# Where VectorE loads the tile numbers in the weighted sums of a graph attention layer

**Profile.** One profiled execution on the slowest core, in us unless ns is written; L12 is line 12 of the kernel. 1 busy time (PEld: TensorE's weight loads), 2 busy tenths in 40 slices (PEclk: granted clock), 3 DMA queues, 4 the chain that ended last, 5 costly groups with the idle time before them and its releaser, 6 DMA issues. The chain is left out here.

```text
span 5507.0 us, 68392 instructions
## 1 busy us (share of the span) xinstructions
PE 4188.6 (76%) x19994; PEld 3157.8 (57%) x19994; DVE 2366.0 (43%) x4715; ACT 1183.2 (21%) x2721; POOL 2134.7 (39%) x2064
## 2 busy tenths in 40 slices
PE   5899955654745776899976999766569999665689
PEld 2566634433643554799976888444447677444455
DVE  4688885557335444366555000322223222222253
ACT  1233320001221000223322444200004333000032
POOL 0577745445256776000010111377750000577710
PEclk9899978886778999999986999568889999778788
DMA  2699954321563333110012999233340000233300
GB/s 75 219 286 287 296 173 130 127 84 45 155 196 104 103 103 102 72 35 7 7 57 78 335 323 307 72 101 102 103 120 1 1 1 15 84 103 103 97 20 15
DMA packets 375626, 639.13 MB, mean 116 GB/s; under 512 B 73045, under 2 KB 269816, under 8 KB 375168
## 3 DMA queue, kind: packets, MB, share of 16 engines
q1 hardware_dynamic: 275006, 342.72, 18.9%
q0 software_dynamic: 100288, 292.14, 18.0%
HBM read 526.12 MB, written 108.57 MB: 115 GB/s over the span
## 5 line engine op out<-in xcount | busy, mean ns | idle before, releaser
L2451 POOL DMA_INDIRECT gathered_rows<-k_table,index x1176 | 1155.8, 983 | 1073.4 <-ACT index L2440 716.0
L2537 PE MATMUL sum_ps<-gathered_rows,hit 128*125 (+1 forms) x3328 | 984.7, 451 | 661.7 <-SPq L2457 430.6
L2537 PEld LDWEIGHTS sum_ps<-gathered_rows,hit 128*125 128x125 f32 (+1 forms) x3328 | 703.3, 221 | 942.8 <-issue 827.4
L96 POOL DMA_INDIRECT rows_all<-kv_table,src_of_visit x416 | 436.6, 1049 | 221.9 <-issue 111.8
L2521 DVE TENSOR_TENSOR node_sums<-node_sums,sum_ps 125x256 f32 x244 | 102.8, 421 | 770.6 <-PE sum_ps L2537 770.6
L1045 PE MATMUL ps_sum<-summand,hit 128*125 128x261 f32 x832 | 259.7, 465 | 180.6 <-DVE odd_sums L1006 162.3
L2440 ACT ACTIVATE index<-src_of_chunk 128x4 int32<-128x4 int32 x294 | 59.2, 205 | 1417.2 <-DMA gathered_rows<-k_table,index 1382.1
L1045 PEld LDWEIGHTS ps_sum<-summand,hit 128*125 128x125 f32 x832 | 176.1, 222 | 264.1 <-issue 232.3
L776 PE MATMUL ps_q<-q,hit_t 125*128 x832 | 294.8, 437 | 22.4 <-issue 20.6
L993 POOL TENSOR_TENSOR summand<-v_rows,scores 128x1024 f32<-128x1024 f32 x104 | 213.2, 2052 | 208.5 <-PE ps_sum L1045 198.3
L2745 PE MATMUL qk_ps<-window_sums,composed 128*128 128x126 f32 (+1 forms) x2400 | 292.1, 279 | 0.0
(11 more groups left out here) (483 smaller groups left out, 6735.4 us busy)
## 6 DMA issues: line engine op xcount, KB each, us to landing
w<-in_L_ffn_W SPq DMA_DIRECT2D x112, 1024.0 KB
v_kept<-rows_all SPq DMA_DIRECT2D x104, 512.0 KB, 5.0
v_rows<-v_kept SPq DMA_DIRECT2D x104, 512.0 KB, 3.6
gathered_rows<-k_table,index POOLq DMA_INDIRECT x1176, 2.7
w<-in_L_ffn_w SPq DMA_DIRECT2D x64, 256.0 KB, 3.8
b<-in_L_ffn_b SPq DMA_DIRECT2D x88, 128.0 KB, 4.6
y_slots<-y SPq DMA_DIRECT2D x32, 256.0 KB, 4.6
y_slots<-y SPq DMA_DIRECT2D x56, 128.0 KB
```

The costliest lines, as they stand in the source:

```text
L96: pool.indirect_dma_start(env.ring[:, k % KEPT_RING, i, :], None, env.kv_table, bass.IndirectOffsetOnAxis(env.src_of_visit[:, k * VB + i:k ...
L2451: pool.indirect_dma_start(self.rows[:, (q % SLOTS) * CHUNKS + c, :], None, self.table, bass.IndirectOffsetOnAxis(self.index[:, q % SLOTS, ...
L2537: mm = pe.matmul(sum_ps[0:rows, k % banks, 0:D], hit[:, g % (lead + 1), i * chunks + c, :], gather.rows[:, ds(first[i] + c, 1), :].rearran ...
```

**Timings so far.**

| | before |
|---|---|
| time, median of 3 | 5515.21 us |
| profiled execution: time / span | 5508.83 / 5507.0 us |
| TensorE matmul busy | 4188.6 us (76%) |
| VectorE busy | 2366.0 us (43%) |
| GpSimd busy | 2134.7 us (39%) |
| ScalarE busy | 1183.2 us (21%) |
| additions of this stage (L1006), 416 | median 0.42 us |
| hits of this stage (L683), 105 | first 177.1, last 1219.2 us, with those of an earlier stage |
| matmul instructions of this stage (L1045), 832 | first 808.6, last 1230.2 us |

**Computes.**

```python
for e in edges:                       # 50,000, sorted by dst
    for h in range(4):
        sums[dst[e], h] += p[e, h] * v[src[e], h]   # 64 values
        norm[dst[e], h] += p[e, h]
```

**Modification.** Each tile number of the next batch is loaded right behind the addition that has the same place in this batch, in place of all four behind the fourth addition. The count of loads, additions and waits stays.

```diff
@block.vector
+                def tile_of(k, i):
+                    return v.value_load(env.tile_of_visit[0:1, k * VB + i:k * VB + i + 1], min_val=0, max_val=T - 1)
+
                 def add(k, tiles):
 
+                    following = []
                     for i in range(VB):
                         if k * VB + i >= 2:
                             v.wait_ge(summed, k * VB + i - 1)
                         here = sum_of[i % 2][:, ds(tiles[i], 1), :].rearrange("p o c -> p (o c)")
                         v.tensor_tensor(here, here, ps_sum[0:P, k % 2, i, 0:VC], ALU.add).then_inc(summed, 1)
+                        if k + 1 < batches:
+                            following.append(tile_of(k + 1, i))
+                    return following
...
-                tiles = tiles_of_batch(v, env.tile_of_visit, 0, T)
+                tiles = [tile_of(0, i) for i in range(VB)]
                 for k in range(batches):
                     v.wait_ge(multiplied, k + 1)
                     if k + SLOTS < batches:
                         hits(k + SLOTS)
-                    add(k, tiles)
-                    if k + 1 < batches:
-                        tiles = tiles_of_batch(v, env.tile_of_visit, k + 1, T)
+                    tiles = add(k, tiles)
```

**Predicted.** VectorE's instruction stream was taken to bound the weighted-sums stage: 104 batches falling from 4.1 to 3.25 us on average save 88 us, nearly all on the path, giving 5427 us, range 5395 to 5470.

**After the run.** New time over old: 0.9854, so faster.

The kernel with the change takes 5432.34 us (median of 4 runs, 5431.06 to 5433.97) against 5514.61 us before (4 runs, 5502.7 to 5521.81): a ratio of 0.9854, 95% interval 0.9838 to 0.9871, 82 us less.

The account below looks back on a forecast made before the run.

Parts of the forecast that it names:

- the stream sets the pace: Weighted-sums stage: VectorE's own instruction stream paces each batch, returning after 4.01 us, with VectorE idle 1.97 us before the hits.
- a load doesn't wait for the arithmetic: Weighted-sums stage: a tile load starts without VectorE's arithmetic draining; the first began before the fourth addition, at 1000.5 against 1000.61.
- the undisturbed batch: Weighted-sums stage: a batch not slowed by TensorE costs what the stream must issue, 3.1 us for 4.0.
- the rest of the stream: VectorE's stream per batch: five vector instructions, their address arithmetic and the waits, estimated at 0.5 to 0.7 us.
- loads that pass under the hits and the additions: Weighted-sums stage: three of four loads, about 0.63 us each, pass under queued hits (0.69 us) and additions (0.42 us each).
- a quarter of the batches held near 4 us by TensorE at 1.2 GHz: Weighted-sums stage: about a quarter of batches run at TensorE's slow clock, where its matmuls hold the batch near 4 us.
- The mean batch: Weighted-sums stage: average batch after the change, slow TensorE batches included, taken as 3.25 us over 104 batches.
- the term for TensorE: Weighted-sums stage: the allowance for batches slowed by TensorE, lifting the batch from 3.1 us to 3.25 us on average.
- The rival: Weighted-sums stage: every load waits for the addition before it, 4.9 us a batch, kernel about 5600 us; slower given 0.04.

**Why the prediction was right.**

**The main cause.** The kernel was forecast at 5427 us and took 5432.34 (before: 5514.61). VectorE's instruction stream, not its arithmetic, held the stage. Before, it stood still for about 1.0 us in each batch, in the waits of the third and fourth addition for the first and second, which ran behind 0.69 us of hits; the four loads (2.5 us) came only after that. With the loads spread between the additions, an addition's wait is over by the time the stream reaches it, unless the hits take longer than about 1.2 us, and the batch falls from 4.00 to 3.09 us where nothing disturbs it. Over the stage that is 419.1 to 336.0 us, 83.1 us less, and the kernel as a whole gained 82 us. With the loads taken out of the loop altogether the batch was 2.31 us, so what filled the rest were indeed the loads.

**Right: the stream sets the pace, a load doesn't wait for the arithmetic, and the undisturbed batch.** It was forecast at 3.1 us (four loads at 2.5 us and, by an estimate, 0.5 to 0.7 us for the rest of the stream) and measured at 3.09.

**Right in effect, loose in its picture: loads that pass under the hits and the additions.** The forecast moved three of the four loads under this work and did not name the waits that they fill. That sounds as if three loads (1.9 us) became free. What came free is the stand in the waits, 4.00 - 3.09 = 0.91 us. Four loads in one row behind the second addition also pass under the hits and additions, and still gave only 3.52 us (5462.94 us): where two additions follow the two before them with no load between, they stop the stream again. With the hits moved between the second and third addition and the loads left in one row the batch was 3.59 us (5475.69 us). Two loads behind every second addition gave 3.12 us (5430.92 us), as much as one behind each. So, by these orders, about half of the gain is that the waits no longer lie behind the hits, and half that loads fill the waits that are left.

**Wrong: a quarter of the batches held near 4 us by TensorE at 1.2 GHz.** After the change the granted clock of the stage was 0.99, and TensorE's matmuls took 2.0 us a batch, so hardly any ran at the lower clock. Nor had they held the stage before: at a granted clock of 0.84, 82 of 93 batches took 4.0 us and only 3 of the hits waited for TensorE, 7.0 us in all. The clock wasn't the source of the gain either: with four loads in a row it was 1.00 from 850 to 1000 us, and the batch 0.43 us longer than with the loads spread.

**Missing: the hits that GpSimd's product stretches, and the odd long batch.** The mean batch was forecast at 3.25 us and measured at 3.24, but for other reasons. After the change the last 91 hits were all longer than the 0.69 us of before, 1.27 us on average. Up to about 1.2 us that hides under the loads; longer ones hold the third addition's wait open, and the 42 batches that began with hits of over 1.35 us took 3.38 us on average, 30 of them 3.3 us. Without the product on GpSimd the hits were back at 0.69 us and the mean batch at 3.15, 0.09 us less. The rest above 3.09 are batches that are about 0.35 us longer: 10 of 93 before and 15 of 93 in the run without the product, none in the run without loads. They stand at fixed places: counted from the end of the stage, the same fifteen batches, every sixth or seventh, are long in the kernel after, in the one with two loads behind every second addition and in the one without the product, and the ten before are among them. In one of them (without the product) the stream's own instructions show the gap, from the second addition's address arithmetic at 950.4 to the load behind it at 950.9, where the next batch has 0.2 us (953.8 to 954.0). That points to a place in the instruction stream and not to another engine's work; what makes the delay is not settled. So the term for TensorE (3.25 - 3.1, about 0.15 us a batch) was wrong, and two terms that were not in the sum, 0.09 and about 0.06 us, happened to have its size: the close hit of the total is in this part luck.

**The rival**, that each load waits for the addition ahead of it (about 5600 us), did not happen: after the change a batch's first load began at 981.9, while the hits ran from 981.75 to 982.95 and the addition ahead of the load had yet to start, at 982.87.

**What to carry to other kernels.**

Where a trace shows "issue" in front of an engine's work, the engine may be held by its own stream; here it was, as the run without the loads showed. What counts then is the sum of what the stream does itself and the waits it meets in order, and work moved into such a wait is free up to the length of the wait: here 0.91 us a batch out of 2.5 us of loads. Before spreading register loads, look for the instructions at which the stream stops, and put enough of the loads ahead of each: here pairs did as well as singles, and a row of four left a second stop. The loads that stay still cost: a batch without them took 2.31 us against 3.24.

**What the runs showed of the hardware.**

VectorE's hits, an operation with two SBUF inputs, and GpSimd's product hold each other up, while the additions, with one input in PSUM, run beside the product undisturbed: the longest lasted 0.429 us after the change, and 0.429 without the product as well. After the change a product of 1.90 us began at 980.50 and ended at 982.40, and hits that were started at 981.75 ended at 982.95; the next product ended at 985.73 and the hits at 986.28: 0.55 us after the product's end both times, most of the 0.69 us that they need alone. Before, the hits came first in most batches and lasted 0.69 us, and the product bore it: its median was 2.118 us, against 1.901 after. The product's lines, in the list of the instructions of the tile `summand`, before and then after:

```profile
L993 POOL TENSOR_TENSOR summand<-v_rows,scores x104: 1898/2118/2411, 806.1 to 1215.5; 128x1024 f32<-128x1024 f32 x104
```

```profile
L993 POOL TENSOR_TENSOR summand<-v_rows,scores x104: 1897/1901/2398, 825.0 to 1155.8; 128x1024 f32<-128x1024 f32 x104
```

The Trainium skill's page "SBUF — State Buffer", section "SBUF: two separate sides", says that a VectorE operation with two SBUF inputs and a GpSimd operation that reads SBUF take a shared pair of ports as an exclusive lock for the whole instruction, and whichever starts first blocks the other. The traces agree as to who waits; but the exclusion is not complete, for without the loads the batch was 2.31 us, less than 0.69 + 1.90 = 2.59 us.

A register load from SBUF costs VectorE's stream 0.30 us for the load, 0.18 us for address arithmetic and 0.02 us for the bounds check, and with the gaps between them about 0.63 us from one load to the next, in a row of four as in a row of two. The Trainium skill's page "DMA: Bandwidth & Descriptors", section "Latency and other measured facts", gives `tensor_load` a floor of about 600 ns and says that the compiler unrolls by four by default to amortize it; it doesn't say what is counted in. The load by itself, 0.30 us, lies under that figure, and the 0.63 us agree with it only if the load's arithmetic, its check and the gaps are counted in. That a row of four is cheaper per load than a row of two doesn't show in any run.
